# Gated attention and fp8 feed-forward: row 1's attention moved in front of row 0's products

## Chip, cores and metric

One core of a Trainium2 chip runs the whole program. The metric is the device time of one execution in microseconds (us).

## The reference

Eight batch rows of 256 tokens and 1024 features. Each row is attended over its own 256 context tokens, and then goes through a gated feed-forward of 2752 inner features, whose inputs and hidden values are rounded to fp8.

```
x   = x + tanh(g_xattn) * attention(key=ctx, value=ctx, query=layernorm(x))
        # sim = ctx . query^T * 256**-0.5, softmax over the context axis, context = sim . value
z   = layernorm(x)
h   = silu(fp8(z / in_scale) . gate^T * s) * (fp8(z / in_scale) . up^T * s)
out = x + tanh(g_ffn) * (fp8(h / in_scale) . down^T * s)
```

## The kernel before

The five engines each run an instruction list written out by hand, and semaphores tie them together; no scheduler moves anything. `row(b)` on TensorE, DVE and ACT makes row b's feed-forward and, between its products, row b+1's layernorm and attention. Row 0's attention has nothing in front of it and stands alone in an opening.

TensorE's row: for each of 11 pairs of 128 inner features (`PAIRS`) `product` makes a gate and an up product out of qT, 16 matmuls of 256 columns each. The next row's steps stand between them: `transpose_means` at pair 3, `scores` at pair 4 (16 float32 matmuls, each recorded as two), `attend` at pairs 5 and 6 (8 float32 matmuls). `down` sums the 22 inner blocks of hq for each of four output groups (two token tiles by two halves of 512) in the banks ps_down0 and ps_down1, one group after another but for the first two, which are interleaved in parts. `q_transposes` turns the next row's quantised vectors. `keep_warm` issues small matmuls whose result nobody reads, `WARM` times, in the opening alone.

DVE's row: for each pair `hidden_product`, `hidden_exponent`, `hidden_range`, `hidden_add`, `hidden_subtract`, `hidden_clip` round the hidden values. Between them stand the next row's statistics (`ln1_stats`), `centre`, `maxima`, `normalise`, `residual1`, `x1_stats`, `norm2` and the rounding of its vectors (`row_exponent`, `row_add`, `row_subtract`, `row_clip`). ACT makes the exponentials, the scaled vectors (`make_z`), the copies of qT (`q_evac`) and silu. GpSimd makes the inverse roots and issues the weights, which its queue converts from float32 to bf16 on the way: ten pairs of gate and up, their tails, and, once row 0's vectors are ready (s_q), w_down in two parts and a tail. SyncE's queue loads each row four times over: x, its transpose x_t, ctx and its transpose ctx_t, 1 MB each, and stores the result.

Since w_down is loaded late, its room holds row 0's z vectors first (z_row0, zmag_row0). The x rows lie in two buffers.

## Time and profile before

| | |
|---|---|
| median of 3 runs | 625.77 us (625.07 to 626.09) |
| the profiled execution | 626.25 us, span 624.0 us |
| TensorE matmul busy | 603.6 us (97%) |
| DVE busy | 482.1 us (77%) |
| ACT busy | 197.9 us (32%) |
| GpSimd busy | 37.3 us (6%) |
| moved by DMA | 59.16 MB, mean 95 GB/s |

The span is what the profiler saw of that execution, from its first to its last instruction; 2.25 us of the time lie outside it. Busy shares are averages over stages with different limits, so they do not say by themselves what bounds a stage.

### The profile page before, as it was taken

The page shows a single profiled execution, that of the slowest core. Times are in us where ns is not written, and L with a number is a line of the kernel's source. Part 1 is how long each engine was busy: PE and PEld are TensorE (multiplying, and loading weights), DVE is VectorE, ACT ScalarE, POOL GpSimd, SP SyncE. Part 2 cuts the span into 40 slices and gives each one's busy share as a digit, 9 for nine tenths or more (in the row PEclk, how much of TensorE's full clock was granted, in tenths as well). Part 3 has the DMA queues.
Part 4 walks back from the last instruction along what each step waited for, and adds up shares of the span by engine and source line. Part 5 has one row for each costly group of instructions (what it writes and reads, how often), then busy time and mean ns, then how long its engine had stood idle before and what let it go on. Part 6 is the DMA issues. An engine that isn't in the chain of part 4 may idle for free.

```text
span 624.0 us, 11168 instructions
## 1 busy us (share of the span) xinstructions
PE 603.6 (97%) x4455; PEld 443.7 (71%) x4478; DVE 482.1 (77%) x1045; ACT 197.9 (32%) x241; POOL 37.3 (6%) x67
## 2 busy tenths in 40 slices
PE   7989994999999999999999999999999999999997
PEld 6688782488766878578674887658785786748863
DVE  4588687576896968967898768969689678995771
ACT  0273243123244224422144132442244221442110
POOL 3430000000000100000000100001000000000000
PEclk9999997999999999999999999999999999999999
DMA  8999997422104022050301322040210500000001
GB/s 314 273 260 214 215 215 182 192 103 68 69 1 168 34 67 67 0 202 2 98 34 55 147 67 67 0 168 34 67 67 0 202 0 0 0 34 35 2 1 68
DMA packets 16022, 59.16 MB, mean 95 GB/s; under 512 B 3648, under 2 KB 3648, under 8 KB 14720
## 3 DMA queue, kind: packets, MB, share of 16 engines
q1 hardware_dynamic: 10672, 41.95, 18.4%
q0 software_dynamic: 5328, 16.91, 13.6%
q8 instruction: 15, 0.25, 0.2%
q14 instruction: 7, 0.06, 0.0%
HBM read 67.38 MB, written 8.39 MB: 121 GB/s over the span
## 4 chain that ended last, share of the span: by engine, by line
PE 93%; DVE 2%; DMA 1%; another core or an unknown queue 1%; issue 1%; ACT 0%; SPq 0%; POOL 0%
PE ps_down L435 25%; PE ps_up L413 24%; PE ps_gate L413 24%; PE ps_misc L371 9%; PE ps_misc L388 8%; PE ps_misc L399 2%; DMA ctxT<-ctx_t 1%; PE ps_gate L418 1%; DVE stats L531 0%; DVE x_row L589 0%; PE ps_down L378 0%; PE ps_misc L360 0%; ACT w_down L291 0%; DVE w_down L663 0%
## 5 line engine op out<-in xcount | busy, mean ns | idle before, releaser
L435 PE MATMUL ps_down<-w_down,hq 128*128 128x512 bf16 x681 | 155.4, 383 | 10.5 <-DMA w_down<-down_tail 8.2
L413 PE MATMUL ps_up<-qT,w_up 128*128 128x256 bf16 x1344 | 161.0, 273 | 1.1 <-ACT qT L299 1.1
L413 PE MATMUL ps_gate<-qT,w_gate 128*128 128x256 bf16 x1344 | 161.1, 273 | 0.0
L413 PEld LDWEIGHTS ps_up<-qT,w_up 128*128 128x128 bf16 x1344 | 130.8, 98 | 22.5 <-issue 5.6
L413 PEld LDWEIGHTS ps_gate<-qT,w_gate 128*128 128x128 bf16 x1344 | 131.1, 98 | 19.0 <-issue 4.2
L435 PEld LDWEIGHTS ps_down<-w_down,hq 128*128 128x128 bf16 x704 | 68.0, 99 | 90.9 <-DMA w_down<-down_tail 8.7
L308 ACT ACTIVATE act_sb<-ps_gate,fac 128x512 f32<-128x512 f32 x80 | 54.7, 686 | 206.2 <-DVE hq L650 148.9
L609 DVE SCALAR_TENSOR_TENSOR act_sb<-ps_up,fac,act_sb 128x512 f32<-128x512 f32 x80 | 59.8, 748 | 34.2 <-PE ps_up L413 28.6
L635 DVE SCALAR_TENSOR_TENSOR act_sb<-hmag,act_sb 128x512 f32<-128x512 bf16 x88 | 60.4, 686 | 1.1
L645 DVE SCALAR_TENSOR_TENSOR hq<-hmag,act_sb 128x512 bf16<-128x512 bf16 x88 | 59.9, 680 | 0.0
L683 DVE SCALAR_TENSOR_TENSOR x_row<-ps_down,fac,x_row 128x512 f32<-128x512 f32 x32 | 23.9, 748 | 44.9 <-PE ps_down L435 44.7
L388 PE MATMUL ps_misc<-ctx_sb,qrow 128*128 128x512 f32 x128 | 57.5, 593 | 0.9 <-DVE qrow L581 0.9
L371 PE MATMUL ps_misc<-ctxT,xT 128*128 128x256 f32 x256 | 56.7, 379 | 0.7 <-DMA ctxT<-ctx_t 0.7
L371 PEld LDWEIGHTS ps_misc<-ctxT,xT 128*128 128x128 f32 x256 | 47.9, 190 | 7.2 <-DVE xT L561 1.0
L291 ACT ACTIVATE zmag<-x_row,nm2r,rs2r 128x1024 bf16<-128x1024 f32 x28 | 34.7, 1238 | 51.6 <-DVE qrow L676 51.2
L243 POOL TENSOR_TENSOR rstd<-veps,nhalf 128x1 f32<-128x1 f32 x32 | 21.1, 660 | 480.1 <-DVE veps L537 480.1
L299 ACT ACTIVATE qT<-ps_misc 128x1024 bf16<-128x1024 bf16 x32 | 31.7, 1014 | 57.2 <-PE ps_misc L399 57.2
L531 DVE BATCH_NORM_STATS2 stats<-x_row 128x6 f32<-128x512 f32 x64 | 41.1, 684 | 8.7 <-DMA x_row<-x 8.0
L388 PEld LDWEIGHTS ps_misc<-ctx_sb,qrow 128*128 128x128 f32 x128 | 23.1, 190 | 24.6 <-issue 23.4
L624 DVE TENSOR_SCALAR hmag<-act_sb 128x512 uint16<-128x512 uint16 x88 | 36.9, 420 | 0.3
L670 DVE SCALAR_TENSOR_TENSOR qrow<-zmag,xT 128x1024 bf16<-128x1024 bf16 x28 | 34.1, 1219 | 0.8 <-PE ps_misc L399 0.6
L293 ACT ACTIVATE xT<-x_row,nm,rs 128x1024 f32<-128x1024 f32 x28 | 34.4, 1227 | 0.0
(66 smaller groups left out, 396.0 us busy)
## 6 DMA issues: line engine op xcount, KB each, us to landing
x_row<-x SPq DMA_DIRECT2D x16, 512.0 KB, 5.3
xT<-x_t SPq DMA_DIRECT2D x8, 1024.0 KB, 4.8
ctxT<-ctx_t SPq DMA_DIRECT2D x16, 512.0 KB, 4.6
ctx_sb<-ctx SPq DMA_DIRECT2D x8, 1024.0 KB, 4.9
out<-x_row SPq DMA_DIRECT2D x14, 512.0 KB, 2.6
w_gate<-gate_main POOLq DMA_DIRECT2D x10, 512.0 KB, 32.7
w_up<-up_main POOLq DMA_DIRECT2D x10, 512.0 KB, 34.7
w_down<-down_main POOLq DMA_DIRECT2D x1, 2816.0 KB, 48.7
```

The source lines that it names most:

```text
L291: act.activation(zmag_slot(a, j), xs[odd][:, t, :], ACT.Identity, bias=nm2r[:, t, w:w + 1], scale=rs2r[:, t, w:w + 1]).then_inc(s_zmag, 1)
L293: act.activation(z_slot(a, j), xs[odd][:, t, :], ACT.Identity, bias=nm2[:, t, w:w + 1], scale=rs2[:, t, w:w + 1]).then_inc(s_z, 1)
L308: act.activation(act_sb[:, p % 2, :], ps_gate[p % 2][:, :], ACT.Silu, scale=fac[:, 2:3]).then_inc(s_silu, 1)
L371: m = pe.matmul(ps_misc[t][:, 0:SEQ], xT[:, k, t * P:(t + 1) * P], ctxT[:, k, :], start=(k == 0), stop=(k == KD - 1))
L388: m = pe.matmul(ps_misc[(g + 1) % 2][:, :], probs[:, t, c * P:(c + 1) * P], ctx_sb[:, t, h * 512:(h + 1) * 512], start=(t == 0), stop=(t = ...
L413: m = pe.matmul(bank[p % 2][:, i * SEQ:(i + 1) * SEQ], wt[:, p, k, i * P:(i + 1) * P], qT[:, w, k, :], start=(k == 0), stop=(k == KD - 1))
L435: m = pe.matmul(ps_down[g % 2][:, :], hq[:, k, t * P:(t + 1) * P], w_down[:, k, h * 512:(h + 1) * 512], start=(k == 0), stop=(k == KI - 1))
L531: return mark(dve.bn_stats(stats[:, t, h, :], xs[odd][:, t, h * 512:(h + 1) * 512]))
L609: dve.scalar_tensor_tensor(out=v, in0=ps_up[p % 2][:, :], scalar=fac[:, 3:4], in1=v, op0=ALU.mult, op1=ALU.mult).then_inc(s_h, 1)
L624: at["exponent"] = mark(dve.tensor_scalar(hmag[:, p % 2, :].bitcast(u16), high, 0x7F80, 0x0040, ALU.bitwise_and, ALU.bitwise_or))
L635: at["sum"] = mark(dve.scalar_tensor_tensor(out=v, in0=hmag[:, p % 2, :], scalar=ROUND, in1=v, op0=ALU.mult, op1=ALU.add))
L645: at["rounded"] = mark(dve.scalar_tensor_tensor(out=hq_pair(p), in0=hmag[:, p % 2, :], scalar=-ROUND, in1=act_sb[:, p % 2, :], op0=ALU.mul ...
```

## The change

It does five things.

1. The attention of rows 0 and 1 both runs in the opening, ahead of row 0's products. Row 1's x_t, ctx_t, ctx and probabilities lie for that time in the rooms of w_down and hq; the z vectors of row 0 move to match. Statistics and roots (stats, mv, veps, rstd, srstd) exist twice. Of the 302 keep-warm matmuls 24 are left.
2. Row 0's transposed x and ctx are no longer loaded. TensorE transposes them (`turn_x`, `turn_context`) into the banks that are free then, ACT copies ctxT out, and DVE takes the mean off while it copies xT.
3. In the opening each `attend` sums over four banks, one step of each bank per context tile, so the first tile's four steps need only the first probabilities.
4. Row 0's down product runs k outer over four banks (ps_down and ps_misc), block after block, and w_down comes in four pieces of 6 blocks (the last of 3 and the tail) with a semaphore each. w_down is issued only when row 1's attention is done (s_att).
5. A third x buffer (NX), with the loops of DVE and ACT unrolled over three rows and SyncE's order changed: the next x loads before the stores. The room comes from GpSimd's descriptor space, 8192 bytes instead of its default. Row 0 of DVE's list keeps row 1's `residual1`, `x1_stats` and `norm2` in its first seven pairs.

```diff
@@ SyncE
+            load_x(0, 0, s_x_first[0][0])
+            for t in range(TT):
+                sp.dma_start(ctx_sb[:, t, :], ctx[0, t * P:(t + 1) * P, :]).then_inc(s_ctx_row0[t], 16)
+            load_x(0, 1, s_x_first[0][1])
+            for t in range(TT):
+                load_x(1, t, s_x_first[1][t])
+            load_xt(1, xT_row1, s_xt_row1)
+            load_ctxt(1, ctxT_row1, s_ctxt_row1)
+            load_ctx(1, ctx_row1, s_ctx_row1)
+            sp.wait_ge(s_wd[3], 32)
+            for t in range(TT):
+                load_x(2, t, s_x[t])
...
@@ GpSimd
-            for t in range(TT):
-                inverse_root(t, t)
+            for i in range(2):
+                for t in range(TT):
+                    inverse_root(TT * i + t, t, i)
             for h in range(2):
-                pool.wait_ge(s_ctxt[h], 16)
+                pool.wait_ge(s_ctxt_row1[h], 16)
+            for p in range(FULL // 2):
+                load_pair(p)
+            for t in range(TT):
+                inverse_root(2 * TT + t, t, 0)
...
             pool.wait_ge(s_q, NJ)
-            pool.dma_start(w_down[:, 0:half, :], down_main[:, 0:half, :]).then_inc(s_wd[0], 16)
-            pool.dma_start(w_down[:, half:KI - 1, :], down_main[:, half:KI - 1, :]).then_inc(s_wd[1], 16)
+            pool.wait_ge(s_att, 2 * NG)
+            for i, k in enumerate(piece_from):
+                ks = slice(k, min(k + STEP, KI - 1))
+                pool.dma_start(w_down[:, ks, :], down_main[:, ks, :]).then_inc(s_wd[i], 16)
...
@@ TensorE
+            def turn_context(t):
+                pe.wait_ge(s_ctx_row0[t], 16)
+                for h in range(2):
+                    for k in range(4):
+                        c = (4 * h + k) * P
+                        m = pe.transpose((ps_gate, ps_up)[t][h][:, k * P:(k + 1) * P], ctx_sb[:, t, c:c + P],
+                                         ident[:, :])
+                    m.then_inc(s_turned, 1)
...
+            def down_row0():
+                pe.wait_ge(s_x1, 2 * NG)
+                for k in range(KI - 4):
+                    if k % 2 == 0:
+                        pe.wait_ge(s_hq, k // 2 + 1)
+                    if k in piece_from:
+                        pe.wait_ge(s_wd[piece_from.index(k)], 16)
+                    for g in range(NG):
+                        down_step(0, g, k)
+                    if k == 2 * STEP - 1:
+                        q_transposes(1, 0)
+                        q_transposes(1, 1)
+                    if k == 3 * STEP - 3:
+                        q_transposes(1, 2)
+                        q_transposes(1, 3)
+                pe.wait_ge(s_hq, PAIRS)
+                pe.wait_ge(s_wd[3], 32)
+                for g in range(NG):
+                    for k in range(KI - 4, KI):
+                        down_step(0, g, k)
...
-            keep_warm(WARM[0])
-            transpose_means(0)
-            keep_warm(WARM[1])
-            scores(0)
-            keep_warm(WARM[2])
-            for g in range(NG):
-                attend(0, g)
-            keep_warm(WARM[3])
-            q_transposes(0, 0)
-            keep_warm(WARM[4])
-            q_transposes(0, 1)
-            keep_warm(WARM[5])
+            keep_warm(WARM)
+            turn_x(0)
+            turn_context(0)
+            turn_mean(0)
+            turn_context(1)
+            scores_row0()
+            transpose_means(1)
+            attend_opening(0)
+            scores(1)
+            attend_opening(1)
+            q_transposes(0, 0)
+            q_transposes(0, 1)
```

How the order moves. TensorE's opening before, from row 0's scores (L371) over its attention (L388) and the keep-warm matmuls (L378) to the first q transposes (L399) and the first gate product (L413):

```order
L371 MATMUL ps_misc<-ctxT,xT 128x256 x16
L378 MATMUL ps_down<-ident_b 128x128 x20
L388 MATMUL ps_misc<-ctx_sb,qrow 128x512 x8
L378 MATMUL ps_down<-ident_b 128x128 x150
L399 MATMUL ps_misc<-ident_b,qrow 128x128 x8
L378 MATMUL ps_down<-ident_b 128x128 x20
L399 MATMUL ps_misc<-ident_b,qrow 128x128 x8
L378 MATMUL ps_down<-ident_b 128x128 x36
L413 MATMUL ps_gate<-qT,w_gate 128x256 x16
```

The same place afterwards, from the rest of row 0's scores (L473) to the first gate product (L556); w_down and hq are row 1's inputs there, in borrowed room, and rows that repeat the four banks are left out:

```order
L473 MATMUL ps_misc<-ctxT,xT 128x256 x12
L468 MATMUL ps_down<-ident,means 128x128 x2
L505 MATMUL ps_gate<-ctx_sb,qrow 128x512 x2
L505 MATMUL ps_up<-ctx_sb,qrow 128x512 x2
...
L473 MATMUL ps_misc<-w_down 128x256 x16
L505 MATMUL ps_down<-w_down,hq 128x512 x2
L505 MATMUL ps_misc<-w_down,hq 128x512 x2
...
L542 MATMUL ps_up<-ident_b,qrow 128x128 x16
L556 MATMUL ps_gate<-qT,w_gate 128x256 x16
```

Row 1's 16 score steps and 8 attend steps now stand where 206 keep-warm matmuls stood, and no keep-warm matmul is left between them. GpSimd's start of the weights before, and afterwards:

```order
L243 TENSOR_TENSOR rstd<-veps,nhalf 128x1 [waits variance_ready] x2
L247 DMA w_gate<-gate_main 128x2048 [waits ctxT_loaded1,ctxT_loaded0]
L248 DMA w_up<-up_main 128x2048
```

```order
L295 TENSOR_TENSOR rstd<-veps,nhalf 128x1 [waits variance_ready] x4
L299 DMA w_gate<-gate_main 128x2048 [waits ctxT_row1_loaded1,ctxT_row1_loaded0]
L300 DMA w_up<-up_main 128x2048
L299 DMA w_gate<-gate_main 128x2048
```

The first weight now stands behind the roots of row 1's two tiles too. Where the last of these comes from shows DVE's list afterwards, from the maximum of row 0's first scores (L774) to row 1's second variance (L710) and means (L723):

```order
L774 TENSOR_REDUCE mx<-ps_misc 128x1 [waits scores_done]
L775 SCALAR_TENSOR_TENSOR nmx<-mx,srstd 128x1 [waits dve_chain]
L701 BN_STATS stats<-x_row 128x6 [waits x_row1_loaded1]
L701 BN_STATS stats<-x_row 128x6
L780 RECIPROCAL rden<-den 128x1 [waits exp_done]
L782 TENSOR_SCALAR qrow<-qrow,rden 128x256 [waits dve_chain]
L705 BN_AGGR mv<-stats 128x2 [waits dve_chain]
L710 TENSOR_SCALAR veps<-mv 128x1 [waits dve_chain]
L723 TENSOR_SCALAR means<-ident,mv 128x128
```

Before, the statistics of row 0's two tiles stood first and nothing of row 1 in the opening. Last, TensorE at row 0's down product before (L435, with the q transposes L399), and afterwards (L569, L542); two rows of x2 are one block, and only two of them before and after the transposes are shown of the first 18:

```order
L435 MATMUL ps_down<-w_down,hq 128x512 x44
L399 MATMUL ps_misc<-ident_b,qrow 128x128 x16
L435 MATMUL ps_down<-w_down,hq 128x512 x22
L399 MATMUL ps_misc<-ident_b,qrow 128x128 x8
L435 MATMUL ps_down<-w_down,hq 128x512 x22
L399 MATMUL ps_misc<-ident_b,qrow 128x128 x8
```

```order
L569 MATMUL ps_down<-w_down,hq 128x512 x2
L569 MATMUL ps_misc<-w_down,hq 128x512 x2
L542 MATMUL ps_up<-ident_b,qrow 128x128 x16
L569 MATMUL ps_down<-w_down,hq 128x512 x2
L569 MATMUL ps_misc<-w_down,hq 128x512 x2
...
L542 MATMUL ps_up<-ident_b,qrow 128x128 x16
L569 MATMUL ps_down<-w_down,hq 128x512 x2
L569 MATMUL ps_misc<-w_down,hq 128x512 x2
...
L569 MATMUL ps_down<-w_down,hq 128x512 x8
L569 MATMUL ps_misc<-w_down,hq 128x512 x8
```

Before, each group had its 22 blocks in a row; now every block goes to four groups, the transposes of row 1 come after 12 and 16 blocks, and the last four blocks stand at the end.

## Rows read from the trace of the kernel before

**Rows 1.** The page: busy tenths, a queue (packets, MB, share), a group (busy, mean ns)
```profile
PE   7989994999999999999999999999999999999997
...
q0 software_dynamic: 5328, 16.91, 13.6%
...
L308 ACT ACTIVATE act_sb<-ps_gate,fac 128x512 f32<-128x512 f32 x80 | 54.7, 686 | 206.2 <-DVE hq L650 148.9
```

**Rows 2.** Windows of row 0's stage; columns in the first line
```profile
core 0: us, PE busy (x) PEld busy (x) DVE busy (x) ACT busy (x) POOL busy (x), PEclk, DMA share, GB/s
41.00:95.00 54.00, 52.88 (x418) 43.51 (x418) 44.30 (x106) 19.18 (x25) 4.41 (x7) 1.00 1.09 216
95.00:126.36 31.36, 23.02 (x118) 10.82 (x119) 17.83 (x29) 7.84 (x8) 0.00 (x0) 0.84 0.64 193
```

**Rows 3.** TensorE's timeline: start, duration (us), line, tiles, count, idle time before
```profile
3.04 5.64 PE L378 MATMUL ps_down<-ident_b 128*128 128x128 bf16 x56 [3.04 <-POOL ident_b L238]
...
11.43 7.14 PE L371 MATMUL ps_misc<-ctxT,xT 128*128 128x256 f32 x32 [0.71 <-DMA ctxT<-ctx_t]
...
20.56 7.13 PE L388 MATMUL ps_misc<-ctx_sb,qrow 128*128 128x512 f32 x16 [0.87 <-DVE qrow L581]
27.53 8.54 PE L378 MATMUL ps_down<-ident_b 128*128 128x128 bf16 x150
...
40.90 1.91 PE L413 MATMUL ps_gate<-qT,w_gate 128*128 128x256 bf16 x16
...
95.11 2.32 PE L435 MATMUL ps_down<-w_down,hq 128*128 128x512 bf16 x10
105.60 9.64 PE L435 MATMUL ps_down<-w_down,hq 128*128 128x512 bf16 x33 [8.18 <-DMA w_down<-down_tail]
...
116.19 4.70 PE L435 MATMUL ps_down<-w_down,hq 128*128 128x512 bf16 x21
120.72 0.61 PE L399 MATMUL ps_misc<-ident_b,qrow 128*128 128x128 bf16 x8
...
126.36 1.91 PE L413 MATMUL ps_gate<-qT,w_gate 128*128 128x256 bf16 x16
```

**Rows 4.** GpSimd's timeline: a first and the last of the weights' DMAs
```profile
13.16 0.71 POOL L247 DMA_DIRECT2D w_gate<-gate_main  x1 [3.62 <-DMA ctxT<-ctx_t]
...
45.23 0.55 POOL L269 DMA_DIRECT2D w_down<-down_tail  x1
```

**Rows 5.** The tile w_down: its DMAs from issue to landing
```profile
DMA to landing us min/median/max: 48.7/59.3/60.3
```

**Rows 6.** Windows with the DMA's share and GB/s in the last two columns
```profile
2.00:19.00 17.00, 14.77 (x121) 13.52 (x122) 7.96 (x23) 0.88 (x4) 7.61 (x16) 1.00 1.00 341
45.00:79.60 34.60, 33.48 (x234) 26.53 (x232) 25.91 (x63) 10.88 (x15) 3.02 (x5) 1.00 1.15 216
```

**Rows 7.** Mean transposes of row 1 in TensorE's timeline, and the product behind them
```profile
55.30 0.38 PE L360 MATMUL ps_misc<-ident,means 128*128 128x128 f32 x2
55.52 1.91 PE L413 MATMUL ps_up<-qT,w_up 128*128 128x256 bf16 x16
```

**Rows 8.** DVE's timeline
```profile
18.61 0.42 DVE L574 TENSOR_REDUCE mx<-ps_misc 128x1 f32<-128x256 f32 x1 [2.83 <-PE ps_misc L371]
...
80.80 1.28 DVE L531 BATCH_NORM_STATS2 stats<-x_row 128x6 f32<-128x512 f32 x2
...
82.44 0.75 DVE L609 SCALAR_TENSOR_TENSOR act_sb<-ps_up,fac,act_sb 128x512 f32<-128x512 f32 x1
...
86.24 0.74 DVE L609 SCALAR_TENSOR_TENSOR act_sb<-ps_up,fac,act_sb 128x512 f32<-128x512 f32 x1
...
88.96 0.74 DVE L609 SCALAR_TENSOR_TENSOR act_sb<-ps_up,fac,act_sb 128x512 f32<-128x512 f32 x1
...
92.32 0.75 DVE L609 SCALAR_TENSOR_TENSOR act_sb<-ps_up,fac,act_sb 128x512 f32<-128x512 f32 x1 [0.34 <-PE ps_up L413]
...
97.20 0.48 DVE L614 SCALAR_TENSOR_TENSOR act_sb<-ps_up,fac,act_sb 128x256 f32<-128x256 f32 x1
```

**Rows 9.** Window: TensorE busy, granted clock, DMA share, GB/s
```profile
100.00:101.00 1.00, 0.00 (x0) 0.57 0.38 82
```

More of the change, by code:

```diff
@@ L120, in gated_xattn_ffn @@
         s_mean = sem("means_transposed")
+        s_turned = sem("row0_context_transposed")
+        s_ctxt_row0 = [sem(f"row0_ctxT_written{h}") for h in range(2)]
+        s_xturned = sem("row0_x_transposed")
+        s_mean_row0 = sem("row0_mean_transposed")
+        s_probt = sem("first_rows_probs_ready")
         s_centred = sem("xT_centred")
@@ L148, in first, with opening, group @@
             return isinstance(b, int) and b == 0
+        def opening(a):
+            return isinstance(a, int) and a < 2
+        def group(a):
+            return 1 if isinstance(a, int) and a == 1 else 0
         def z_slot(a, j):
@@ L223, in _ @@
+            for b in range(1, BATCH - 2):
+                row(b)
+            for t in range(TT):
+                store(BATCH - 2, t)
             for g in range(NG):
-                store_half(BATCH - 1, g, 1)
+                store_half(BATCH - 1, g)
             for t in range(TT):
@@ new lines, in turn_x, with turn_mean @@
+            def turn_x(t):
+                pe.wait_ge(s_x_first[0][t], 16)
+                for h in range(2):
+                    if t == 1:
+                        pe.wait_ge(s_ctxt_row0[h], 1)
+                    for k in range(4):
+                        c = (4 * h + k) * P
+                        m = pe.transpose((ps_down, ps_gate)[t][h][:, k * P:(k + 1) * P], xs[0][:, t, c:c + P],
+                                         ident[:, :])
+                    m.then_inc(s_xturned, 1)
+            def turn_mean(t):
+                pe.wait_ge(s_copied, t + 1)
+                pe.transpose(ps_misc[1][:, t * P:(t + 1) * P], means[:, t, :], ident[:, :]).then_inc(s_mean_row0, 1)
@@ L354, in transpose_means, with score_step @@
             def transpose_means(a):
                 pe.wait_ge(s_copied, TT * a + TT)
-                if not first(a):
+                if not opening(a):
                     pe.wait_ge(s_qe, NJ * a)
+                    pe.wait_ge(s_out, NG * (a - 1))
                 for t in range(TT):
-                    m = pe.transpose(ps_misc[1][:, t * P:(t + 1) * P], means[:, t, :], ident[:, :])
+                    m = pe.transpose(mean_bank(a)[:, t * P:(t + 1) * P], means[:, t, :], ident[:, :])
                 m.then_inc(s_mean, 1)
+            def score_step(a, t, k):
+                left, right = (xT_row1, ctxT_row1) if group(a) else (xT, ctxT)
+                m = pe.matmul(ps_misc[t][:, 0:SEQ], left[:, k, t * P:(t + 1) * P], right[:, k, :],
+                              start=(k == 0), stop=(k == KD - 1))
+                if k == KD - 1:
+                    m.then_inc(s_score, 1)
@@ L456, in row @@
                 for p in range(PAIRS):
-                    if p != 1 or not first(b):
-                        product(b, p, 0)
-                    if p == 0 and first(b):
-                        q_transposes(b, 2)
-                        product(b, 1, 0)
-                        q_transposes(b, 3)
+                    product(b, p, 0)
                     if following:
@@ new lines, in ln1_moments, with ln1_stats, norm1 @@
+            def ln1_moments(a, t):
+                need(row_at["sums", t])
+                need(aggregate(a, t))
+                variance(a, t)
+                dve.tensor_scalar(means[:, t, :], ident[:, :], 0.0, mv[group(a)][:, t:t + 1, 0], ALU.mult, ALU.add)\
+                    .then_inc(s_copied, 1)
+            def ln1_stats(a, t, i):
+                ln1_sums(a, t, i)
+                ln1_moments(a, t)
+            def norm1(a):
+                n = TT * a + TT if opening(a) else 2 * TT * a + TT
+                dve.wait_ge(s_rstd, n)
+                return mark(dve.tensor_scalar(srstd[group(a)][:, :], rstd[group(a)][:, :], SCORE_SCALE, None, ALU.mult))
@@ new lines, in centre @@
+            def centre(a, t):
+                at = xT_row1 if group(a) else xT
+                if t == 0:
+                    dve.wait_ge(s_mean, a)
+                    if group(a):
+                        dve.wait_ge(s_xt_row1, 16)
+                    else:
+                        dve.wait_ge(s_xt, 16 * a - 16)
+                for h in range(2):
+                    v = at[:, 4 * h:4 * h + 4, t * P:(t + 1) * P]
+                    dve.tensor_tensor(v, v, mean_of(a, t), ALU.subtract).then_inc(s_centred, 1)
@@ L773, in row @@
                     row_clip(1)
-                residual2(b, 0, odd)
+                if not first(b):
+                    residual2(b, 0, i)
                 if following:
@@ L778, in row @@
                     row_subtract(a, 2)
-                residual2(b, 1, odd)
+                if not first(b):
+                    residual2(b, 1, i)
                 if following:
```

463 lines of the change are left out of this document (282 added, 181 removed).

## The prediction

> **What bounds the kernel now.** I read the page first: TensorE's busy digits are 9 in nearly all of the 40 slices of 15.6 us except at the start and in the seventh, and the weights' queue (q0, the converting loads that GpSimd issues) moves 16.91 MB [rows 1]. Two stretches come next [rows 2]: from 41 to 95 us the DMA engines are busy all the time (1.09, their packets overlap), and from 95 to 126.36 us TensorE works only 23.0 of 31.4 us. TensorE's own timeline says where the stretches end [rows 3]: row 0's first product starts at 40.90, its down product at 95.11, that one stands still until 105.60, and row 1's first product starts at 126.36. From there to the end TensorE hardly waits [rows 1], so 624.0 - 126.36 = 497.6 us are untouched, and the whole question is when row 1's first product starts. I call that moment R. It is 126.36 before.
>
> Two limits meet in front of R. The first is the weights' traffic. The down weights are issued until 45.23 [rows 4] and the last lands 60.3 us later [rows 5], at 45.23 + 60.3 = 105.5; this is what ended the 8.18 us idle time before the matmul at 105.60 [rows 3]. Nothing but the amount of data ahead of them delays them, as the DMA share shows. The second is TensorE's work once they are there: 20.8 us from 105.60 to 126.36, for the 11 inner blocks of w_down that land last are needed by every one of the four output groups in turn.
>
> **Weights earlier.** Each copy of a row (x, x_t, ctx or ctx_t) is 256 x 1024 x 4 bytes = 1.05 MB. Before, eight of them stand ahead of or among the weights (8.4 MB), afterwards six (6.3 MB), as row 0's two transposed ones are made on chip. Plain loads ran at 341 GB/s from 2 to 19 us with their start-up, weights alone at 216 GB/s [rows 6]. The 2 to 19 us window moved 341 x 17 = 5.8 MB; the remaining 0.5 MB at that rate takes 1.5 us, so all row data is in at about 20.5 at the latest, or at 19 if no weights share the engines. But GpSimd now issues no weight before it has done four inverse roots (before: two), and the last of these needs DVE's statistics of row 1's second tile, which stand in DVE's order behind the maximum of row 0's first scores. Before, the first weight was issued at 13.16 [rows 4]. My working of the opening (next part) gives about 20 to 21. So the transfers start at 21.5, one or two microseconds are left idle, and 16.91 MB at 216 GB/s take 78.3 us: everything lands by 21.5 + 78.3 + 1 for the last receipt = 100.8, against 105.5. Bounds: with no gap and no receipt 19 + 78.3 = 97.3; with the opening 3 us late and the whole traffic 2 us slower 105.8.
>
> **The opening.** Removed: 302 keep-warm matmuls, of which 24 stay. Added in front of row 0's first product: 33 float32 transposes on TensorE (16 context, 16 x, and one more mean step, as the two means are now apart). Two such take 0.22 us (55.30 to the next start at 55.52) [rows 7], so 0.11 each at full clock, 3.6 us together, and 7 us at half clock. ACT's four float32 evictions of 128x512 have no row; the nearest are its 0.69 us for a step of that size out of PSUM and DVE's 0.75 for one [rows 1, 8]; I take 0.7. DVE gains two means (about 0.3 each) and two new statistics pairs. Following the waits: context tile 0 turned by 9.0, tile 1 by 10.9, first half of the scores 11 to 13, x tile 1 turned, scores over at about 20 instead of 18.6 [rows 3]. The first maximum at 17 lets DVE finish row 1's statistics at about 20. Attention of row 0 runs 21 to 27.5 (before 20.56 to 27.69), as the k-outer order over four banks has no wait for DVE inside it.
>
> Then the 14 us of row 1's attention (16 score steps at 0.43 = 7.0 and 8 attend steps at 0.86 = 6.9, the durations of 11.43 and 20.56 [rows 3]) go where 150 + 20 + 36 keep-warm matmuls stood, while DVE and ACT make row 0's quantised vectors. Scores 27.5 to 34.4; attend from 34.4 or the first probabilities to about 41. That is hidden if the quantised vectors are not ready sooner: before, 40.90 was set by them. DVE has row 1's two maxima and two normalisations in that chain, 0.6 us each (a maximum takes 0.42 [rows 8] and its scaling 0.16; a normalisation about as much), 2.4 together. I take row 0's first product at 40.9 + 2.4 + 1.2 for the later scores = 44.5. Range 42.5 to 49.
>
> **Row 0's stage.** Before, products take 95.11 - 40.90 = 54.2 us, of which 7.0 + 6.9 + 0.2 (means) are row 1's attention; 40.1 remain. DVE takes 2.72 us for a pair with nothing else (86.24 to 88.96) and 4.88 for the pair with row-vector work (92.32 to 97.20) [rows 8]; TensorE needs 3.5. DVE now also does two residual steps in these pairs (0.75 each, as the step at 82.44), two statistics (80.80 to 82.44, 1.64 each) and two norm2 (3.80 from 82.44 to 86.24, less 2.72: 0.54 each). With 0.34 for an exponent and 2.16 for the pair with the row vector, ten pairs take 27.2 + 1.5 + 3.3 + 1.1 + 2.5 = 35.6 us, against 10 x 3.5 = 35 for TensorE. They are level, so I add 0.7 of stall: the products end at 44.5 + 40.8 = 85.3. That the last pair is left to DVE is harmless, since four banks are filled k outer and the last blocks are needed last.
>
> **The down product.** It has 88 matmuls at 0.216 (the 21 recorded from 116.19 to the transposes at 120.72 [rows 3]: 19.0 in all) and four transposes of row 1 at 0.45 (1.8). Weights land in pieces of 6 blocks (1.57 MB, 7.3 us each), the last with 3 blocks and the tail (0.92 MB, 4.3 us). With all in at 100.8 the pieces land at 82, 89.3, 96.5 and 100.8. TensorE from 85.3 takes pieces 0 and 1 (10.4 us) to 95.7, two transposes to 96.6, then piece 2 with the other two transposes and the final 16 matmuls: 5.2 + 0.9 + 3.5, and about 1 us because the third and fourth quantised vectors of row 1 come from DVE at about 101 to 103. R is then 96.6 + 10.6 = 107.2. By the weights alone it is 96.5 + 9.6 = 106.1; by DVE's chain of row 1's vectors 103 + 0.45 + 1.7 + 3.5 = 108.7 at its latest. Three limits lie within 3 us; I take 107.7. The half-clock stretch goes as well: TensorE stood idle from 97.43, the granted clock fell to 0.57 in 100 to 101, and the 33 matmuls from 105.60 took 9.64 us where 33 x 0.216 = 7.1 would do [rows 3, 9].
>
> **The sum.** R falls from 126.36 to 107.7, by 18.7 us: 8.2 idle and 2.5 of half clock, 14.1 of row 1's attention moved into keep-warm time, less 3.6 for the later first product, 0.7 DVE stall, about 1 for vectors and the rest in waits for pieces. The later rows keep their period: the third x buffer lets loads start earlier, but TensorE did not wait for x there. The profiled execution took 626.25 us with a span of 624.0, and stands 0.5 above the median 625.77. So 626.25 - 18.7 = 607.6, and by the median 607.1. I forecast 607.
>
> **A rule that speaks against it.** The rows show that the first 56 keep-warm matmuls took 5.64 us, 0.101 each, and the 150 later ones 8.54, 0.057 each [rows 3]: the first ran at the pace of 1.2 GHz, the later ones at that of 2.4. The new kernel gives it 24 and then transposes with waits between them. If these do not bring the array to 2.4 GHz, the 33 transposes cost 3.6 us more and the first scores up to 4 us more, GpSimd's first weight moves from 21 to about 25, and R follows it one for one: 111.7 and 611. The Trainium skill, "TensorE: Matmul & The Clock Gate", Part 4: PE-mode transpose, says that transpose mode does not count as TensorE being busy for the clock; by it this rival is the forecast, without it 607 stands. The trace before has no long run of transposes, so it cannot tell.
>
> **The rivals.** (1) The forecast, R from 104.5 to 110: chance 0.62. (2) The cold opening just priced, or any other delay in it that holds back GpSimd's first weight: R 110 to 115, time 610 to 614; for it speak the 24 keep-warm matmuls, against it that float32 matmuls of scores kept the clock before: 0.17. (3) The transfers finish as early as the bound allows and DVE keeps up: R 102 to 104.5, time 602 to 604; it needs the first product by 42.5: 0.09. (4) Little is gained, because two thirds of w_down wait for something else: its load now waits for row 1's attention (8 attend steps) as well as row 0's vectors. At about 47 both are done and the queue still has 28 us of gate and up weights to move, so this costs nothing until the issue is later than 75; with a 10 us delay beyond that, R = 118 and 617: 0.06. (5) Slower: the clock stays at 1.2 GHz from the first score to row 0's products because the opening is full of short waits. Price: 14 us of attention per row twice is 28 us more, 4 for the transposes, less about 6 hidden behind DVE, so the first product comes at 70, R at 133 and the time at 632. It decides from 19 us of extra TensorE time on; against it speaks that the clock survived waits of 0.5 to 1 us in the old opening: 0.04. No change (0.02) would be a mixture of (4) and (5).
>
> **How the numbers follow.** A difference under 0.2% (1.3 us) is about what cannot be told from no change. Cases 1 to 4 are all faster: 0.94; same 0.02; slower 0.04. The range takes case 1 whole with most of 2 and 3: 603 to 613.5.
>
> **What would show it.** First weight issue near 20 to 21 and the last landing near 101; first product at 44 to 45; no idle time above 2 us in row 0's down product and a clock of 1.00 through it; row 1's first product at 107 to 108; a row period after it of 72.9 as before. A granted clock or pace at half in 8 to 20 us would make it rival 2; an idle time on q0 of more than 3 us between row data and weights would shift everything by that; DVE behind by more than two pairs in row 0's products would show as waits of TensorE for hidden_made.

## The result and the profile after

The changed kernel takes 607.44 us (median of 4 runs, 607.16 to 608.18) against 625.93 us of the kernel before on the same chip (4 runs, 625.07 to 626.47): the ratio is 0.9709, with a 95% interval of 0.9697 to 0.9722, and 18.5 us are gained. The profiled execution took 608.18 us, the longest of the four, with a span of 606.1.

The page after, same lines as [rows 1]:

```profile
span 606.1 us, 10694 instructions
...
PE   7989989999999999999999999999999999999997
...
q0 software_dynamic: 5616, 16.91, 14.3%
```

The 4 in TensorE's seventh digit has become a 9, and the weights' queue moves the same 16.91 MB. TensorE's timeline after, columns as in [rows 3], shows where:

```profile
3.03 2.74 PE L435 MATMUL ps_misc<-ident_b 128*128 128x128 bf16 x24 [3.03 <-POOL ident_b L290]
5.57 1.92 PE L453 MATMUL ps_down<-ident,x_row 128*128 128x128 f32 x8
7.28 1.71 PE L442 MATMUL ps_gate<-ident,ctx_sb 128*128 128x128 f32 x8
...
8.94 1.04 PE L442 MATMUL ps_up<-ident,ctx_sb 128*128 128x128 f32 x8
10.31 1.97 PE L473 MATMUL ps_misc<-ctxT,xT 128*128 128x256 f32 x8 [0.34 <-ACT ctxT L336]
...
25.98 7.07 PE L473 MATMUL ps_misc<-w_down 128*128 128x256 f32 x32
...
42.62 1.91 PE L556 MATMUL ps_gate<-qT,w_gate 128*128 128x256 bf16 x16 [1.63 <-issue]
...
81.69 1.05 PE L556 MATMUL ps_up<-qT,w_up 128*128 128x256 bf16 x8
83.71 0.59 PE L569 MATMUL ps_down<-w_down,hq 128*128 128x512 bf16 x2 [0.97 <-DMA w_down<-down_main]
...
90.98 0.59 PE L569 MATMUL ps_down<-w_down,hq 128*128 128x512 bf16 x2 [1.94 <-DMA w_down<-down_main]
...
98.28 0.59 PE L569 MATMUL ps_down<-w_down,hq 128*128 128x512 bf16 x2 [1.07 <-DMA w_down<-down_main]
...
107.81 1.91 PE L556 MATMUL ps_gate<-qT,w_gate 128*128 128x256 bf16 x16
```

Row 1's scores (25.98) run in the opening, row 0's first product starts at 42.62 (before 40.90), its down product at 83.71 (before 95.11), and the one wait of 8.18 us at 105.60 has become three of 0.97, 1.94 and 1.07. Row 1's first product, the moment R, starts at 107.81; before it was 126.36. That is 18.55 us earlier. Behind R stand 606.1 - 107.81 = 498.3 us, and before 497.6, so the spans of the two profiled executions differ by 17.9 us; the gain is all in front of R.

GpSimd's start of the weights, as in [rows 4], and the time from issue to landing of the last DMA of w_down (line 321, issued at 48.1), which answers to [rows 5]:

```profile
18.41 0.55 POOL L295 TENSOR_TENSOR rstd<-veps,nhalf 128x1 f32<-128x1 f32 x1 [2.15 <-DVE veps L710]
18.96 0.71 POOL L299 DMA_DIRECT2D w_gate<-gate_main  x1
```

```profile
DMA to landing us min/median/max: 54.3/54.3/54.3
```

The last weight is in at 48.1 + 54.3 = 102.4; before it was 105.5. Windows after (TensorE, its weight loads, DVE, ACT, GpSimd, then the granted clock, the DMA share and GB/s) show both ends of that traffic and the first full row period:

```profile
18.00:19.00 1.00, 1.00 (x7) 0.82 (x7) 0.49 (x4) 0.00 (x0) 0.59 (x2) 1.00 0.78 311
19.00:20.00 1.00, 1.00 (x6) 0.52 (x5) 0.88 (x4) 0.26 (x1) 1.00 (x2) 1.00 0.00 0
20.00:21.00 1.00, 1.00 (x4) 0.52 (x3) 1.00 (x3) 0.40 (x2) 1.00 (x3) 1.00 0.93 66
...
100.00:101.00 1.00, 1.00 (x6) 0.49 (x5) 0.97 (x2) 0.00 (x0) 0.00 (x0) 1.00 0.73 137
101.00:102.00 1.00, 1.00 (x10) 0.56 (x8) 0.10 (x1) 0.00 (x0) 0.00 (x0) 1.00 0.24 45
107.81:180.72 72.91, 72.88 (x523) 52.94 (x522) 60.22 (x132) 23.68 (x29) 2.77 (x4) 1.00 0.33 116
```

The DMA engines stand still from 19 to 20 us, between the row data and the first weight. TensorE's clock is 1.00 at 100 to 101, where it was 0.57 [rows 9]. A later row takes 72.91 us, and TensorE is busy for 72.88 of them.

### The profile page after: what moved, and what is told of

Read it like the earlier page. It is cut to its first block, busy times and chain, and to the rows that moved or that the text cites. A ratio compares the mean times of both kernels' runs of the same rounds, so it can differ in the third digit from the quotient of the medians.

```text
span 606.1 us, 10694 instructions
## 1 busy us (share of the span) xinstructions
PE 591.6 (98%) x4232; PEld 431.3 (71%) x4232; DVE 481.6 (79%) x1047; ACT 197.4 (33%) x243; POOL 38.8 (6%) x69
## 3 DMA queue, kind: packets, MB, share of 16 engines
q0 software_dynamic: 5616, 16.91, 14.3%
## 4 chain that ended last, share of the span: by engine, by line
PE 85%; DMA 7%; DVE 6%; issue 1%; POOL 0%; another core or an unknown queue 0%; POOLq 0%; DVEq 0%
PE ps_down L569 21%; PE ps_up L556 21%; PE ps_gate L556 21%; PE ps_misc L473 9%; DMA w_down<-down_main 7%; PE ps_misc L505 7%; PE ps_misc L542 2%; PE ps_misc L569 1%; DVE qrow L867 1%; DVE w_down L860 1%; PE ps_gate L561 1%; DVE hq L844 1%; PE ps_up L505 1%; PE ps_gate L505 1%; PE ps_misc L435 0%
## 5 line engine op out<-in xcount | busy, mean ns | idle before, releaser
L556 PE MATMUL ps_gate<-qT,w_gate 128*128 128x256 bf16 x1344 | 161.1, 273 | 1.6 <-issue 1.6
L556 PE MATMUL ps_up<-qT,w_up 128*128 128x256 bf16 x1344 | 161.0, 273 | 1.1 <-ACT qT L366 1.1
L569 PE MATMUL ps_down<-w_down,hq 128*128 128x512 bf16 x660 | 149.7, 379 | 4.5 <-DMA w_down<-down_main 4.0
L556 PEld LDWEIGHTS ps_up<-qT,w_up 128*128 128x128 bf16 x1344 | 130.8, 98 | 21.8 <-issue 5.0
L556 PEld LDWEIGHTS ps_gate<-qT,w_gate 128*128 128x128 bf16 x1344 | 131.2, 98 | 20.3 <-issue 5.2
L569 PEld LDWEIGHTS ps_down<-w_down,hq 128*128 128x128 bf16 x660 | 63.1, 98 | 80.4 <-issue 4.8
L880 DVE SCALAR_TENSOR_TENSOR x_row<-ps_down,fac,x_row 128x512 f32<-128x512 f32 x30 | 22.4, 748 | 36.5 <-PE ps_down L569 36.2
L473 PE MATMUL ps_misc<-ctxT,xT 128*128 128x256 f32 x224 | 50.0, 380 | 0.7 <-ACT ctxT L336 0.3
L473 PEld LDWEIGHTS ps_misc<-ctxT,xT 128*128 128x128 f32 x224 | 41.8, 190 | 6.7 <-DVE xT L744 1.3
L505 PE MATMUL ps_misc<-ctx_sb,qrow 128*128 128x512 f32 x96 | 43.2, 592 | 0.0
L366 ACT ACTIVATE qT<-ps_misc 128x1024 bf16<-128x1024 bf16 x24 | 23.7, 1013 | 37.2 <-PE ps_misc L542 37.2
L860 DVE SCALAR_TENSOR_TENSOR xT<-zmag,xT 128x1024 f32<-128x1024 bf16 x28 | 34.0, 1216 | 0.1
```

What stands on the lines that cost most here:

```text
L473: m = pe.matmul(ps_misc[t][:, 0:SEQ], left[:, k, t * P:(t + 1) * P], right[:, k, :], start=(k == 0), stop=(k == KD - 1))
L505: m = pe.matmul(attend_bank(a, g)[:, :], probs_of(a)[:, t, c * P:(c + 1) * P], right[:, t, h * 512:(h + 1) * 512], start=(t == 0), stop=(t ...
L556: m = pe.matmul(bank[p % 2][:, i * SEQ:(i + 1) * SEQ], wt[:, p, k, i * P:(i + 1) * P], qT[:, w, k, :], start=(k == 0), stop=(k == KD - 1))
L569: m = pe.matmul(down_bank(b, g)[:, :], hq[:, k, t * P:(t + 1) * P], w_down[:, k, h * 512:(h + 1) * 512], start=(k == 0), stop=(k == KI - 1))
L860: row_at["sum", j] = mark(dve.scalar_tensor_tensor(out=v, in0=zmag_slot(a, j), scalar=1.5 * MIN_NORMAL * ROUND, in1=v, op0=ALU.max, op1=AL ...
```

## The experiments

In the text, "after" is the changed kernel. Medians are given with the ratio to the kernel before, which ran beside each of them with a median of 625.4 to 626.4 us. Two traces can be compared only to about a microsecond: after and the kernel of the fourth experiment run the same list up to R, but their first products start at 42.62 and 41.37 us, because the pace of the first transposes doubled earlier in the second (the first eight took 1.92 and 1.27 us).

**The down product group by group (from after).** Row 0's down product sums one output group after the other in two banks again, and DVE's residual steps of row 0 return to their places between row 1's vectors; all else stays.

```diff
-            return (ps_down[0], ps_down[1], ps_misc[0], ps_misc[1])[g] if first(b) else ps_down[g % 2]
+            return ps_down[g % 2]
...
-            down_row0()
+            pe.wait_ge(s_x1, 2 * NG)
+            down_grouped(0, 0, KI - 4)
+            down_grouped(1, 0, KI // 2)
+            down_grouped(0, KI - 4, KI)
+            down_grouped(1, KI // 2, KI)
+            q_transposes(1, 0)
+            q_transposes(1, 1)
+            down_grouped(2, 0, KI)
+            q_transposes(1, 2)
+            down_grouped(3, 0, KI)
+            q_transposes(1, 3)
```

> The changed kernel with row 0's down product done group by group in two banks, as before the change (w_down still in four pieces), all else as changed. My theory: row 1's attention in the opening is worth little by itself, because row 0's down product then only waits longer for w_down; the k-outer order is what turns it into time. Group 0 meets the third piece at 98.3 us; from there 60 or so matmuls of 0.216 (13 us), four transposes (1.8) and about 2 us at half clock after a 7 us idle time follow: row 1's first product at 117 to 119 instead of 107.8, time 617 to 619. Rival: the attention's 14 us are worth their full price and the order only the rest of the 18.5, so the time is 610 to 612.

Measured: 618.9 us (618.58 to 619.21), ratio 0.9892 [0.9876, 0.9909], as the theory said and not as the rival did. TensorE's timeline of it:

```profile
83.19 1.46 PE L569 MATMUL ps_down<-w_down,hq 128*128 128x512 bf16 x6 [0.81 <-DMA w_down<-down_main]
90.47 2.72 PE L569 MATMUL ps_down<-w_down,hq 128*128 128x512 bf16 x6 [5.83 <-DMA w_down<-down_main]
97.77 9.58 PE L569 MATMUL ps_down<-w_down,hq 128*128 128x512 bf16 x32 [4.58 <-DMA w_down<-down_main]
...
118.47 1.91 PE L556 MATMUL ps_gate<-qT,w_gate 128*128 128x256 bf16 x16
```

and a window of it, the granted clock third from the end:

```profile
97.00:102.00 5.00, 4.23 (x11) 1.51 (x12) 0.00 (x0) 0.00 (x0) 0.00 (x0) 0.50 0.70 141
```

The weights land as early as in after, but with one group at a time there are only 6 matmuls to do per piece (about 1.3 us) where a piece needs 7.3 us to land. The waits add up to 11.2 us instead of 4.0. The granted clock is already 0.50 behind the first long one: from 90 to 93 us the profile has 0.50, and the 6 matmuls at 90.47 take 2.72 us where the 6 before took 1.46. It is still 0.50 behind the second, so that 32 matmuls take 9.58 us where 32 x 0.216 = 6.9 would do. R is 118.47. So the other parts of the change together are worth 625.6 - 618.9 = 6.7 us, and k outer with its four banks is worth another 618.9 - 607.4 = 11.5 on top of them.

**K outer alone (from before).** The kernel before, with row 0's down product k outer over four banks and w_down in four pieces; two x buffers as before.

```diff
+        def down_bank(b, g):
+            return (ps_down[0], ps_down[1], ps_misc[0], ps_misc[1])[g] if first(b) else ps_down[g % 2]
...
-            pool.dma_start(w_down[:, 0:half, :], down_main[:, 0:half, :]).then_inc(s_wd[0], 16)
-            pool.dma_start(w_down[:, half:KI - 1, :], down_main[:, half:KI - 1, :]).then_inc(s_wd[1], 16)
+            for i, k in enumerate(piece_from):
+                ks = slice(k, min(k + STEP, KI - 1))
+                pool.dma_start(w_down[:, ks, :], down_main[:, ks, :]).then_inc(s_wd[i], 16)
...
+                if first(b):
+                    down_row0()
+                    return
```

> The kernel before with only the down product of row 0 changed: k outer over four banks, w_down in four pieces of 6 blocks, row 1's vectors turned in the banks ps_up, residuals of row 0 behind them. Attention, transposed loads and x buffers stay as before. My theory: the products still end at 95.1 us, the pieces land at about 86 to 101 and the last at 105.5, so the idle time of 8.2 us and the half-clock stretch disappear and TensorE's own work is the limit: 95.1 + 19.0 + 1.8 = 116, time 615 to 617. Rival, that the order alone is limited by the weights: 105.5 + 3.5 + 2 = 111, time 610 to 611. Rival, that it is worth nothing without the freed banks: 625.

Measured: 620.76 us (619.58 to 620.94), ratio 0.9922 [0.9906, 0.9939]; 4.9 us faster, and less than expected. R is 116.16, which is 10.2 us earlier, and no matmul waits for w_down, as expected. About half of that is lost again behind R. TensorE's timeline of it:

```profile
116.16 1.91 PE L432 MATMUL ps_gate<-qT,w_gate 128*128 128x256 bf16 x16
...
126.10 1.16 PE L432 MATMUL ps_gate<-qT,w_gate 128*128 128x256 bf16 x9 [2.79 <-DVE act_sb L655]
```

DVE's timeline of it, and the last rows of SyncE's:

```profile
123.47 1.28 DVE L577 BATCH_NORM_STATS2 stats<-x_row 128x6 f32<-128x512 f32 x2 [6.37 <-DMA x_row<-x]
```

```profile
115.41 0.34 SPq L197 DMA_DIRECT2D out<-x_row  x1
115.80 0.43 SPq L182 DMA_DIRECT2D xT<-x_t  x1
118.34 0.33 SPq L178 DMA_DIRECT2D x_row<-x  x1
```

The same load in the kernel before:

```profile
121.08 0.43 SPq L163 DMA_DIRECT2D x_row<-x  x1
```

K outer makes all four output groups of row 0 ready within the last 3.5 us of the down product, where groups in turn are ready one after the other, far apart. With two buffers, row 2's x must wait until row 0's output has left that room: the store is issued at 115.41 and the load at 118.34, 2.2 us behind R (in the kernel before it was issued at 121.08, 5.3 us ahead of R), and DVE, whose statistics of row 2 stand in front of the gate steps of row 1's products, stands 6.37 us. TensorE runs out of free banks and waits 2.79 us. In this trace the rows behind R take 617.5 - 116.16 = 501.3 us instead of 497.6. The profiled execution was also the fastest, at 619.58 us with a mean granted clock of 0.999; the three others took 620.7 to 620.9 at 0.996 and 0.997, so in them some clock was lost too, at a place that no trace shows. This is a wait that the kernel before did not show and that the prediction did not see.

**K outer and the third x buffer (from the kernel just shown).** Row 0's x gets a buffer of its own and row 2's x is loaded as soon as w_down is in.

```diff
-        xs = [sb(f"x_row{i}", [P, TT, DIM], f32) for i in range(2)]
+        xs = [sb(f"x_row{i}", [P, TT, DIM], f32) for i in range(3)]
...
                         sp.wait_ge(s_wd[3], 32)
+                        for t in range(TT):
+                            load_x(2, t, 0)
...
-                    if following:
+                    if following and b > 0:
                         sp.wait_ge(s_store[t], 16 * b + 16)
```

> The kernel before with k outer in row 0's down product (as in the run of that alone, 620.8) and in addition a third x buffer for row 0, so that row 2's x is loaded as soon as w_down has landed and not behind row 0's stores. If the third buffer's worth is the wait that k outer creates in row 1, the stall of 2.8 us at row 1's third pair is gone, row 1's first product stays at 116.2, and the time is 617.0 to 617.8. If the stall has another cause, the time stays at 620 to 621.

Measured: 616.18 us (616.01 to 616.38), ratio 0.9848 [0.9834, 0.9861], 4.6 us less than without the buffer and slightly better than expected. All waits of TensorE in it from 90 to 200 us (engine, tile, line, for whom; total, times, longest):

```profile
PE ps_up L423 <- DVE qrow L727: 0.6, 1, 0.6
```

The wait for `act_sb` is gone, and the rows behind R (116.57 in its trace) take 614.3 - 116.57 = 497.7 us again. The buffer is worth 4.6 us next to k outer: 2.79 of it is the wait in the trace, the rest may be the clock that the kernel without it lost in its other executions. What it is worth without k outer was not run; the kernel before shows no wait that it could remove.

**The third buffer's order taken back (from after).** Row 2's x is issued only when row 0's output is stored.

```diff
             sp.wait_ge(s_wd[3], 32)
-            for t in range(TT):
-                load_x(2, t, s_x[t])
...
             for t in range(TT):
                 store(0, t)
+                sp.wait_ge(s_store[t], 16)
+                load_x(2, t, s_x[t])
```

> The changed kernel with its three x buffers, but row 2's x is loaded only after row 0's stores have landed, as two buffers would force. The kernel before with k outer alone stood still for 2.8 us in row 1, where DVE waited 6.4 us for row 2's x, and its rows after row 0 took 3.4 us longer; in the prediction I gave the third buffer no value. If that wait is what the buffer removes, row 1's first product stays at 107.8, TensorE waits 2.5 to 3.5 us at row 1's third pair and the time is 610 to 611. If the wait had another cause, the time stays at 607.4.

Measured: 616.35 us (615.75 to 616.93), ratio 0.9846 [0.9832, 0.9859]: 8.9 us slower than after (8.6 by the ratios). The mechanism was as stated, its price three times the one expected. SyncE's timeline of it, and TensorE's:

```profile
101.01 0.34 SPq L215 DMA_DIRECT2D xT<-x_t  x1
101.39 0.91 SPq L220 DMA_DIRECT2D ctxT<-ctx_t  x2
102.34 0.66 SPq L223 DMA_DIRECT2D ctx_sb<-ctx  x1
105.63 0.35 SPq L227 DMA_DIRECT2D out<-x_row  x1
113.01 0.33 SPq L212 DMA_DIRECT2D x_row<-x  x1
```

```profile
119.97 3.60 PE L556 MATMUL ps_gate<-qT,w_gate 128*128 128x256 bf16 x16 [6.44 <-DVE act_sb L808]
```

The store of 105.63 is over only at 113.01, 7.4 us later, where the kernel with k outer alone needed 118.34 - 115.41 = 2.9: three megabytes of row 2's other inputs had been issued on the same queue from 101.01 to 102.34. I had taken the shorter landing. R is 106.37 and no later than in after, so all of the loss lies behind it. TensorE then stands 6.44 us, and a window of it shows what follows:

```profile
120.00:125.00 5.00, 5.00 (x24) 3.57 (x25) 4.86 (x13) 0.69 (x1) 0.00 (x0) 0.50 0.84 300
```

The clock is at its lower level (0.50) from 120 to 125: 16 matmuls of a product take 3.60 us instead of 1.91.

**Two more megabytes in front of the weights (from after).** Row 0's x_t and ctx_t are loaded again, ahead of row 1's x on the same queue, into room that nobody reads (the last gate and up weights', before they come); the last five pairs of weights wait for them.

```diff
+            for w, m in ((w_gate, x_t), (w_up, ctx_t)):
+                spare = w[:, FULL - 2:FULL, :, :].rearrange("p a k n -> p (a k n)").bitcast(f32)\
+                    .rearrange("p (k n) -> p k n", n=SEQ)
+                sp.dma_start(spare, m[0, :, :, :]).then_inc(s_extra, 16)
             for t in range(TT):
                 load_x(1, t, s_x_first[1][t])
...
+            pool.wait_ge(s_extra, 32)
             for p in range(FULL // 2, FULL):
                 load_pair(p)
```

> The changed kernel with two loads of 1.05 MB added to SyncE's queue where row 0's transposed x and context would be loaded, into room of the last gate and up pairs that nobody reads in time; the on-chip transposes stay. If the weights' landing sets row 1's first product, 2.1 MB at about 0.41 MB per us are 5.1 us, of which 1.4 fill the idle time of the DMA engines at 19 to 20.4: everything after lands 3.7 to 5 us later, time 611.0 to 612.5. If row 0's vectors or DVE set it, as the rival says, the time stays within 1 us of 607.4.

Measured: 611.27 us (611.15 to 611.74), ratio 0.9771 [0.9755, 0.9787]: 3.8 us slower than after, within the range expected. The first weight is issued at 22.47 instead of 18.96 and the last lands at 52.9 + 53.0 = 105.9 instead of 102.4, 3.5 later; R is 111.22, 3.4 later. It is not a clean test of the traffic alone, since the same loads stand before row 1's x: DVE waits 3.19 us for it ahead of row 0's `xT`, and GpSimd's fourth root, and with it the first weight, comes later for the same reason. TensorE waits 3.62 us for `xT`, and the clock falls behind that wait:

```profile
18.41 5.41 PE L479 MATMUL ps_misc<-ctxT,xT 128*128 128x256 f32 x16 [3.62 <-DVE xT L750]
```

The granted clock is 0.62 from 18 to 20 us, and these 16 take 5.41 us instead of 3.72. Row 0's first product moves from 42.62 to 47.38. The waits for w_down still come to 2.8 us. So R moves with the weights (3.4 and 3.5 us) although the opening has slipped by 4.8, which says that the weights, not the opening, set R in after.

**No keep-warm matmuls at all (from after).** The 24 in front go too; TensorE's first work is then the transposes.

```diff
-            keep_warm(WARM)
             turn_x(0)
```

> The changed kernel without its 24 keep-warm matmuls. In the changed kernel's trace the 8 transposes from 5.57 us run at 0.21 each and those from 8.94 at 0.11, so the pace of 2.4 GHz came during transposes. If transposes raise the clock by themselves, it comes about 2.5 us later than 8.7, that is at 11 to 12, which costs 0.5 to 1.5 us: time 607.5 to 609. Rival: only real matmuls raise it, and it comes during the scores at 14 or later, all 33 transposes at 0.21 each; the first weight is then issued 3 us or more later and the time is 610 to 612. The Trainium skill (TensorE: Matmul & The Clock Gate, Part 4: PE-mode transpose) states that transpose mode does not count as TensorE being busy; by it the rival holds.

Measured: 608.45 us (608.14 to 608.58), ratio 0.9723 [0.9707, 0.9739], 1.0 slower than after. TensorE's timeline of it:

```profile
5.43 1.94 PE L453 MATMUL ps_down<-ident,x_row 128*128 128x128 f32 x8 [5.43 <-DMA x_row<-x]
7.29 1.97 PE L442 MATMUL ps_gate<-ident,ctx_sb 128*128 128x128 f32 x8
...
9.27 1.16 PE L442 MATMUL ps_up<-ident,ctx_sb 128*128 128x128 f32 x8
10.77 1.97 PE L473 MATMUL ps_misc<-ctxT,xT 128*128 128x256 f32 x8 [0.34 <-ACT ctxT L336]
```

The first 16 transposes take 1.94 and 1.97 us per eight, those from 9.27 on run at nearly twice the pace (eight in 1.16 us, which in after took 1.04), and the scores behind them run as in after (eight in 1.97 us). The windows of the profile give the granted clock as 1.00 from 4 to 13 us, also where the pace is half, so the level is read from the pace here. Nothing but transposes had run before the pace doubled: they suffice for the full pace. It came at about 9.4 us, earlier than the 11 to 12 that I had expected, and the time was in the range.

**The first weights earlier (from after).** GpSimd issues the first pair of weights behind the third of the four roots and without the wait for row 1's ctx_t.

```diff
-            for i in range(2):
-                for t in range(TT):
-                    inverse_root(TT * i + t, t, i)
-            for h in range(2):
-                pool.wait_ge(s_ctxt_row1[h], 16)
-            for p in range(FULL // 2):
+            for n in range(2 * TT - 1):
+                inverse_root(n, n % TT, n // TT)
+            load_pair(0)
+            inverse_root(2 * TT - 1, 1, 1)
+            for p in range(1, FULL // 2):
                 load_pair(p)
```

> The changed kernel with GpSimd's first pair of weights issued after the third inverse root instead of after the fourth and after the landing of row 1's transposed context. In the changed kernel's trace the first weight is issued at 18.96 and the DMA engines move nothing from 19 to 20. If that gap goes through to the end, row 1's first product comes 1.2 to 1.7 us earlier (106.1 to 106.6) and the time is 605.8 to 606.3. Rival: early weights only take the engines from row 1's context, whose landing then delays row 1's attention, and the time is 607.4 or more.

Measured: 606.15 us (605.97 to 606.39), ratio 0.9681 [0.9668, 0.9695], as expected; R is 105.25, earlier than the 106.1 to 106.6 expected. GpSimd's timeline of it:

```profile
15.91 0.71 POOL L299 DMA_DIRECT2D w_gate<-gate_main  x1
```

The first weight is issued at 15.91 (after: 18.96), and the waits for w_down fall from 4.0 to 1.9 us, in two; the last weight lands at 47.8 + 52.0 = 99.8. The idle microsecond of the DMA engines and the overlap with the row data are together worth 1.3 us of time (by the ratios 1.8).

**Smaller pieces of w_down (from after).** Pieces of 3 blocks instead of 6; row 1's transposes stay behind the same blocks.

```diff
-STEP = 6
+STEP = 3
...
-        s_wd = [sem(f"down_weights{i}") for i in range(4)]
+        s_wd = [sem(f"down_weights{i}") for i in range(len(range(0, KI - 1, STEP)))]
```

> The changed kernel with w_down in pieces of 3 blocks instead of 6, each with its own semaphore; the transposes of row 1 stay after blocks 11 and 15. TensorE waited 0.97, 1.94 and 1.07 us for pieces (4.0 in all) after the last products. With half the size a piece's first block comes 3.65 us earlier; blocks 0 to 17 are then ahead of the last landing at 102.4, and only the final 16 matmuls (3.5 us) stand behind it: row 1's first product at 105.9, time 605.3 to 605.8. Rival: row 1's quantised vectors from DVE are the limit within 0.5 us, and the time stays at 607.

Measured: 605.77 us (605.09 to 606.56), ratio 0.9678 [0.9664, 0.9691], 1.7 us less than after and as expected; R is 105.43 in its trace. The waits are 0.30, 0.82 and 0.74; the last is the end of the traffic itself, and this kernel's last 16 matmuls start on it:

```profile
101.98 1.89 PE L569 MATMUL ps_down<-w_down,hq 128*128 128x512 bf16 x8 [0.74 <-DMA w_down<-down_tail]
103.71 1.89 PE L569 MATMUL ps_misc<-w_down,hq 128*128 128x512 bf16 x8
```

**Both, the best version.** The edits of the last two kernels together.

```diff
-STEP = 6
+STEP = 3
...
+            load_pair(0)
+            inverse_root(2 * TT - 1, 1, 1)
```

> Both edits together: the first pair of weights early and pieces of 3 blocks. If the last landing sets the end of row 0's down product in both, they add up: row 1's first product at 104.3 to 104.8, where TensorE's own work (82.8 + 19.0 + 1.8 = 103.6) is nearly the limit, time 603.9 to 604.5. Rival, that one of the two is hidden behind DVE's chain of row 1's vectors: 605.5 or more.

Measured: 604.17 us (603.82 to 604.38), ratio 0.9648 [0.9635, 0.9661]. It beats both kernels, as expected; it is 3.3 us below after by the medians and 0.0061 x 626 = 3.8 by the ratios. TensorE's timeline of it, where row 0 ends:

```profile
97.92 0.62 PE L541 MATMUL ps_up<-ident_b,qrow 128*128 128x128 bf16 x8 [0.27 <-DVE qrow L872]
...
100.54 1.89 PE L568 MATMUL ps_down<-w_down,hq 128*128 128x512 bf16 x8 [0.27 <-DMA w_down<-down_tail]
102.27 1.89 PE L568 MATMUL ps_misc<-w_down,hq 128*128 128x512 bf16 x8
```

DVE's quantised vectors, the weights and TensorE's own work are now within 0.3 us of each other; these 0.27 us twice are all its waits from 80 to 110 us.

## Why the prediction came out, and which steps did not

**The frame held.** R decides and the rest is untouched: R was forecast at 107.7 and is 107.81, the rows behind it take 498.3 us instead of 497.6, and the forecast 607 stands against 607.44. That R is this close is luck: the third piece of w_down came 1.7 us later than forecast (98.28 against 96.6), and what stands behind it took 9.5 us where the forecast had 11.1 (10.6, and 0.5 for the choice among three limits). Two traces of this list also differ by about a microsecond before R, so a hit within 0.1 us says no more than one within 1.

**Weights earlier: the landing forecast too early by 1.6 us.** The first issue came at 18.96 (forecast 20 to 21) and the gap on the DMA engines was the lower end of the one to two microseconds. But everything was in at 102.4, not 100.8. The term that was mis-sized is the transfer itself: it took 102.4 - 20.0 = 82.4 us where the sum had 78.3 + 1, and its start 1.5 us before the forecast hid half of that. The rate in the middle was 214 GB/s (the page's slices), close to the 216 taken, and costs 0.7 us; most of the rest is at the ends: 66 GB/s in 20 to 21, 137 in 100 to 101 and 45 in 101 to 102, with a DMA share of 0.24. A sum that divides all bytes by the middle rate misses both ends; I had put 1 us for the last receipt in their place.

**The opening: forecast too late by 1.9 us.** It costs 42.62 - 40.90 = 1.7 and not 3.6. Transposes at full clock took the 0.11 each that I charged, the first 16 twice that, and ACT's evictions 0.6 against 0.7. The 1.2 for later scores were not needed: DVE starts the statistics behind row 0's attention at 25.25, where it was 25.08 before. DVE's work on row 1 cost 1.7 and not 2.4: the second of row 0's quantised vectors is ready at 40.05 and was at 38.20. TensorE's own list ends row 1's attention at 39.93, so both limits meet there. The rival of a cold opening fell: row 0's second eight context transposes already run at the full pace (8.94), and the kernel without any keep-warm matmul shows that transposes suffice.

**Products: forecast too late by another 0.7.** They end at 82.74, that is 40.12 after the first, and TensorE does not stall for DVE in them. DVE keeps up: in front of one of its last gate steps, at 80.01, it waits 0.38 us for TensorE.

**The down product: right in form, short in its waits.** The pieces landed at 83.7, 91.0 and 98.3 (forecast 82, 89.3, 96.5), and TensorE, ready earlier than forecast, waited 4.0 us for them. The work is the 20.8 us forecast: 82.74 + 20.8 + 4.0 = 107.5, and 0.3 of small gaps. The early opening and products (2.6 us in all) were spent as waits for late weights. The microsecond I set aside for row 1's vectors was not needed: the last of them is made by 101.1, and its transposes stand at 101.73. The half-clock stretch went, as forecast.

**The third x buffer: this step failed.** The prediction said that TensorE did not wait for x in the kernel before, and gave the buffer nothing. The first half is true and the conclusion is wrong: the edit next to it creates the wait. K outer ends four groups at once, so a two-buffer kernel stores row 0 and loads row 2 at the last moment (2.79 us of TensorE, 4.6 us of time). In after, undoing the order alone costs 8.9 us. The total was not harmed, since the change contains both, but a forecast of k outer alone by the same sum would have been wrong, as my expectation for that kernel was.

**Where the 18.5 us come from.** All without k outer: 6.7. K outer alone: 4.9 with two x buffers, 9.3 with three. The third buffer is in both the 6.7 and the 9.3, and still their sum of 16.0 is less than 18.5. The traces fit this reading, which no run isolates: each part removes what limits the other. With groups in turn the earlier weights are met by waits and a half clock, and with k outer alone the weights are no limit any more and 14 us of row 1's attention still stand in front of R. The two loads saved are worth about 3.8 of it or less, by the run that put as many bytes back, which also delayed the opening. The single effects of moving the attention into the keep-warm time, of the transposes on TensorE and of the four-bank attention were not separated.

## What to carry to other kernels

When one edit changes the moment at which several outputs are done, look up who stores them and what is loaded into their room: a wait absent from the trace before says nothing about the kernel after. Once a stage is limited by traffic, work saved ahead of it only becomes waiting; start the traffic earlier and cut what waits for it into smaller pieces. Sum a transfer with its slow first and last microseconds, not at its middle rate.

## What the runs showed of the hardware

- Float32 transposes suffice to bring TensorE to its full pace. With no other matmul before them, eight took 1.94 us at 5.43 (the pace of the lower level, 1.2 GHz), and eight took 1.16 us from 9.27 on and 1.04 us in after (that of 2.4 GHz). The Trainium skill, "TensorE: Matmul & The Clock Gate", Part 4: PE-mode transpose, says that transposes do not count as TensorE being busy; in this case they did, by the pace, and the measurement decides.
- A store of 0.5 MB took 7.4 us when three megabytes of loads had been issued on the same queue 3.3 to 4.6 us before it, and 2.9 us in the kernel where the last of ctx_t and ctx had been issued 8 us before it.
- The work behind a long wait is part of its price. Behind 6.44 us without work the granted clock was 0.50 for five microseconds of products, behind 5.83 us it was 0.50 for the 6 matmuls that followed and for those behind the next wait of 4.58, and behind 3.62 us it was 0.62 from 18 to 20 us. Waits of 2.79 us (k outer alone, profiled execution) and of 0.97, 1.94 and 1.07 us (after) left it at 1.00.
